# Nine QR columns a sample, factor rounds in the last pass, final rotation by pairs of samples

**Profile.** How to read it: one execution, slowest core, us unless ns; L and a number is a source line. 1 busy time by engine, 2 the same in 40 slices (tenths; PEclk the granted TensorE clock), 3 DMA queues, 4 the chain that set the end, 5 groups by cost and what they waited for, 6 DMA issues and landing times.

```text
span 614.1 us, 15480 instructions
## 1 busy us (share of the span) xinstructions
PE 557.0 (91%) x5265; PEld 469.2 (76%) x5265; DVE 394.8 (64%) x1174; ACT 235.4 (38%) x452; POOL 214.7 (35%) x572
## 2 busy tenths in 40 slices
PE   5888898999999999999998999899989999879997
PEld 3657776988788878887888788878887988669754
DVE  4447755885588658865787478757875786452343
ACT  3201541435443543345334533453346344413121
POOL 3001204444335443533353445344444443222100
PEclk9998867999999999999999999999999999988999
DMA  8757001310331023102310132023201310500012
GB/s 288 268 145 250 12 2 52 87 39 4 87 103 41 2 78 106 46 2 70 107 54 2 62 108 60 2 58 106 67 2 58 107 50 3 164 31 1 0 59 96
DMA packets 31632, 44.23 MB, mean 72 GB/s; under 512 B 5042, under 2 KB 24546, under 8 KB 30962
## 3 DMA queue, kind: packets, MB, share of 16 engines
q1 hardware_dynamic: 29542, 42.49, 22.3%
q10 hardware_dynamic: 2060, 1.34, 0.8%
HBM read 20.13 MB, written 4.52 MB: 40 GB/s over the span
## 4 chain that ended last, share of the span: by engine, by line
PE 50%; DVE 23%; issue 12%; DMA 5%; POOL 5%; ACTq 1%; DVEq 1%; ACT 1%; SPq 1%; POOLq 1%
PE bank L325 46%; DVE rowmax L1380 4%; DVE Pc L1256 4%; DMA q_st<-nm_lo 2%; DVE h L1331 2%; PE bank L498 2%; DVE av L1252 1%; DVE w_j L1250 1%; DMA raw_fc<-in_w_fc 1%; DVE xb L1410 1%; DVE gated L1408 1%; DVE h_lo L1358 1%; PE bank L489 1%; DVE a_j L1263 1%; POOL qs L1063 1%
## 5 line engine op out<-in xcount | busy, mean ns | idle before, releaser
L1380 DVE TENSOR_REDUCE rowmax<-bank 128x2 f32<-128x512 f32 x128 | 85.3, 688 | 11.2 <-PE bank L325 9.8
L325 PE MATMUL bank<-h_hi,wqkv_hi 128*128 128x256 f32 (+2 forms) x445 | 87.7, 295 | 2.4 <-DVE h_hi L1347 2.2
L1061 POOL TENSOR_TENSOR qs<-SR,power 96x1 f32<-96x1 f32 x64 | 36.1, 564 | 135.9 <-ACT SR L899 135.8
L1082 POOL TENSOR_TENSOR g_lo<-g,g_hi 128x256 fp32r<-128x256 f32 x72 | 52.6, 731 | 79.5 <-ACT g_hi L947 78.8
L944 ACT ACTIVATE g<-bank,bfc 128x256 f32<-128x256 f32 x72 | 34.2, 474 | 91.3 <-PE bank L325 91.3
L910 ACT ACTIVATE probs<-bank 128x1024 f32<-128x1024 f32 x64 | 63.3, 1022 | 15.1 <-PE bank L325 14.5
L325 PEld LDWEIGHTS bank<-h_hi,wqkv_hi 128*128 128x128 f32 (+2 forms) x445 | 63.5, 184 | 6.4 <-issue 5.3
L325 PE MATMUL bank<-h_hi,wfc_hi 128*128 128x256 f32 x216 | 61.0, 288 | 3.7 <-DVE h_hi L1362 3.7
L325 PE MATMUL bank<-Pc,a_j 96*96 96x64 f32 x512 | 56.2, 254 | 7.7 <-DVE a_j L1263 5.8
L325 PEld LDWEIGHTS bank<-Pc,a_j 96*96 96x96 f32 x512 | 51.5, 168 | 13.0 <-DVE a_j L1263 8.8
L325 PE MATMUL bank<-k_st,q_st 72*128 72x256 f32 x256 | 56.2, 306 | 5.8 <-DVE rowmax L1380 3.9
(11 more groups left out here) (197 smaller groups left out, 1217.9 us busy)
## 6 DMA issues: line engine op xcount, KB each, us to landing
q_st<-qk_hi SPq DMA_DIRECT2D x32, 90.0 KB
q_st<-qk_lo SPq DMA_DIRECT2D x32, 90.0 KB
k_st<-qk_hi SPq DMA_DIRECT2D x28, 90.0 KB
k_st<-qk_lo SPq DMA_DIRECT2D x28, 90.0 KB
xa<-in_x SPq DMA_DIRECT2D x8, 288.0 KB, 2.9
xb<-in_x SPq DMA_DIRECT2D x8, 288.0 KB, 2.9
gate_bc<-gate_scratch SPq DMA_DIRECT2D x8, 288.0 KB, 3.7
x_scratch<-xb SPq DMA_DIRECT2D x7, 288.0 KB, 2.2
```

Of the source, the lines that this page charges most:

```text
L325: return pe.matmul(out, lhsT, rhs, start=start, stop=stop)
L1061: glink(n, k, 1, pool.tensor_tensor(root_j, SR[:, j], power[0:KP, 0:1], ALU.pow))
L1082: pool.tensor_tensor(g_lo[:, j, :], g32[:, j % NG, :], g_hi[:, j, :].bitcast(f32), ALU.subtract).then_inc(S["glo_out"], 1)
L1380: dve.tensor_reduce(rowmax[:, :, h], bank[:, 4 + h % 2, :].rearrange("p (t m) -> p t m", t=NT), AX.X, ALU.max).then_inc(S["max_out"], 1)
```

**Starting point.**

| | before |
|---|---|
| median of 3 runs | 615.77 us (613.98 to 618.01) |
| profiled execution | 615.88 us, span 614.1 us |
| PE, PEld busy | 557.0 us (91%), 469.2 us (76%) |
| DVE, ACT, POOL busy | 394.8 us (64%), 235.4 us (38%), 214.7 us (35%) |
| chain that ended last | PE 50%, DVE 23%, issue 12%, DMA 5%, POOL 5% |

**Task.**

```python
# B, N, D = 8, 256, 288; H = 16 heads; HID = 4 * D; float32
def layer0(x, t_emb):
    ada = silu(t_emb) @ w_ada + b_ada
    shift_a, scale_a, gate_a, shift_f, scale_f, gate_f = split(ada, 6)
    x = x + gate_a * attn(modulate(ln(x), shift_a, scale_a))   # qkv, softmax, proj
    h = modulate(ln(x), shift_f, scale_f)
    h = gelu(h @ w_fc1 + b_fc1) @ w_fc2 + b_fc2
    return x + gate_f * h

def layer1(x, cond, P, W, b):            # P: 288 x 64
    U, _ = qr(P)
    v = silu(cond) @ W.T + b             # upper triangle of a 64 x 64 skew matrix A, one a sample
    R = expm(A)
    z = x @ U
    return x + (z @ R - z) @ U.T

return layer1(layer0(x, cond), cond, P, W, b)
```

**Patch.** The QR takes nine columns in each of the first seven passes, and the 64th at the start of the last. The fifth column of a pass stands behind the last fc1 tile, before the transposes of the row maxima. In the last pass the factor rounds 0 to 10 take the place of the other columns, between fc1 and max tiles. One round, which makes all eight matrices, is left behind the projection of the last sample. Pairs of samples share the 128 partitions in the final rotation, and the fills of the last MLP are changed.

```diff
-QR_STEPS = R // B
+QR_STEPS = R // (B - 1)
+FIRST_ROWS = {1: 1, 2: 2, 4: 3, 6: 4}
-FACTOR_ROUNDS = 13
+FACTOR_ROUNDS = 12
...
# TensorE, factor rounds
                 elif k > 10:
-                    for q in range(Q4):
-                        b = (k - 11) * Q4 + q
-                        p = slice(b // Q4 * R, (b // Q4 + 1) * R)
-                        last = mm(bank[0:R, 4 + q, 0:D], XT[p, q, :], QT[p, :], True, True)
+                    for b in range(B):
+                        p, q = slice(b // Q4 * R, (b // Q4 + 1) * R), b % Q4
+                        last = mm(bank[b % 2 * R:(b % 2 + 1) * R, 4 + b // 2, 0:D], XT[p, q, :], QT[p, :], True, True)
...
# TensorE, attention of a pass
-                qr(n, 4, 7)
+                if not last_attention:
+                    qr(n, 5, 7)
...
-                qr(n, 5, 7)
-                pv(n, 0)
+                if not last_attention:
+                    qr(n, 6, 7)
+                pv(n, 0, last_attention)
...
# TensorE, max stage of a pass
-                    if j in (2, 4, 6):
+                    if last_attention:
+                        if j >= 2:
+                            factor(2 * j - 6 if j > 3 else j - 2)
+                    elif j in (2, 4, 6):
                         qr(n, j // 2, 7)
+                    elif j == 8:
+                        pe.wait_ge(S["exp_out"], n * PER_SAMPLE_SQ + EXP_ROUNDS)
+                        qr(n, 4, 6)
...
                     if j < FT - 1:
                         max_scores(n, 2 * j + 1)
-                max_transpose(n)
+                        if last_attention and j > 3:
+                            factor(2 * j - 5)
+                if last_attention:
+                    pe.wait_ge(S["fac_out"], FACTOR_ROUNDS - 1)
+                max_transpose(n, 1 if last_attention else 4)
...
# TensorE, first pass
-                if k in (2, 4, 6):
-                    qr(0, k // 2, 7)
+                if k in FIRST_ROWS:
+                    qr(0, FIRST_ROWS[k], 7)
...
# TensorE, the end
-            qr(n, 7, 7)
-            row_used(n, 7)
             proj(n)
-            fill(8, 2)
-            factor(0)
+            factor(FACTOR_ROUNDS - 1)
             fill(20, 2)
+            pe.wait_ge(S["fac_out"], FACTOR_ROUNDS)
             t2(n)
-            factor(1)
+            fill(12, 2)
             fc1(n, 0)
-            fill(6, 5)
-            factor(2)
             pe.wait_ge(S["x2_out"], (n + 1) * NT)
             for j in range(1, FT):
                 fc1(n, j)
-                fill(2, 5)
-                factor(j + 2)
                 if j >= 2:
                     fc2(n, j - 2)
             fc2(n, FT - 2)
-            factor(FT + 2)
             fc2(n, FT - 1)
-            factor(FT + 3)
...
-            def subspace(n):
-                pe.wait_ge(S["x3t_out"], n + 1)
-                pe.wait_ge(S["x3t_rest"], n + 1)
+            def subspace(u):
+                pe.wait_ge(S["x3t_out"], 2 * u + 2)
+                pe.wait_ge(S["x3t_rest"], 2 * u + 2)
+                at_least(pe, S["y_out"], 4 * u)
                 for kb in range(KB):
-                    last = mm(bank[0:R, 4 + n % 2, 0:N], U_q[:, kb, :], x3T[n % 2][:, kb, :], kb == 0, kb == KB - 1)
+                    for f in range(2):
+                        last = mm(bank[f * R:(f + 1) * R, 4, 0:N], U_q[:, kb, :], x3T[f][:, kb, :], kb == 0, kb == KB - 1)
...
-            def rotate(n):
-                pe.wait_ge(S["z_out"], n + 1)
-                at_least(pe, S["y_out"], n * NT)
-                for tt in range(NT):
-                    mm(bank[:, 6 + tt, 0:D], z_sb[n % 2][:, tt * P128:(tt + 1) * P128], rot_out[:, n, :],
-                       True, True).then_inc(S["rot_pe"], 1)
+            def rotate(u):
+                pe.wait_ge(S["z_out"], u + 1)
+                for tt in range(NT):
+                    for f in range(2):
+                        rows = slice(f * R, (f + 1) * R)
+                        mm(bank[:, ROT_BANK[f][tt], 0:D], z_sb[u % 2][rows, tt * P128:(tt + 1) * P128], rot_out[rows, u, :],
+                           True, True).then_inc(S["rot_pe"], 1)
...
-            for n in range(B):
-                subspace(n)
-                if n >= 1:
-                    rotate(n - 1)
-                if n + 2 < B:
-                    x3_turn(n + 2)
-            rotate(B - 1)
+            for u in range(B // 2):
+                subspace(u)
+                if u + 1 < B // 2:
+                    x3_turn(u + 1)
+                rotate(u)
...
# VectorE, max stage of a pass
+                    if last_attention:
+                        if h in (4, 6) or h >= 8:
+                            factor(h - 6 if h >= 8 else h // 2 - 2)
+                    else:
+                        if h in (5, 9, 13):
+                            qr_sign(n, h // 4)
+                        if h in (6, 10, 14):
+                            qr_row(n, h // 4)
...
-                neg_max(n)
+                if last_attention:
+                    factor(FACTOR_ROUNDS - 2)
+                    neg_max(n)
+                else:
+                    qr_sign(n, 4)
+                    neg_max(n)
+                    qr_row(n, 4)
```

More of the change, by code:

```diff
@@ L158, in build @@
         gated = sb("gated", [P128, 2, D])
[L161 to L167, removed]
+        fac = sb("fac", [P128, 2 * D + 9 * R])
+        rot_out = probs[:, 0:2].rearrange("p a b c n -> p (a b c n)")[:, 0:Q4 * D].rearrange("p (b d) -> p b d", b=Q4)
+        U_q = fac[0:KP, 0:KB * R].rearrange("p (a j) -> p a j", a=KB)
+        QT = fac[:, KB * R:KB * R + D]
+        UhT = fac[0:R, KB * R + D:KB * R + 2 * D]
+        Gm, L, LT, ET, UT1, Xq = (fac[0:R, 2 * D + (KB + k) * R:2 * D + (KB + k + 1) * R] for k in range(6))
         dcol = small[0:R, 0:2]
         x3T = (h32[0:KP], g32[0:KP])
-        z_sb = (gated[0:R, 0, 0:N], gated[0:R, 1, 0:N])
+        z_sb = (gated[:, 0, 0:N], gated[:, 1, 0:N])
         x_back = q_st[:].bitcast(f32).rearrange("p h n -> p (h n)")
@@ L202, in build @@
         EXP_ROUNDS = TAYLOR + 2
+        ROT_BANK = ((5, 6), (7, 3))
         block = ctx.enter_context(nc.Block())
@@ L315, in _ @@
             for n in range(B):
-                sp.wait_ge(S["y_out"], (n + 1) * NT)
+                sp.wait_ge(S["y_out"], 4 * (n // 2) + 3 + n % 2)
                 load(t["y"][n], y_sb[n % 2][:], y_stored[n % 2])
@@ L453, in factor @@
                     for kb in range(KB):
-                        last = pe.transpose(bank[0:R, 6, kb * KP:(kb + 1) * KP], V[:, kb, :], ident[0:KP, 0:KP])
+                        last = pe.transpose(bank[0:R, 7, kb * KP:(kb + 1) * KP], V[:, kb, :], ident[0:KP, 0:KP])
                 else:
@@ L458, in factor @@
                     for kb in range(KB):
-                        last = mm(bank[0:R, 6, 0:R], V[:, kb, :], V[:, kb, :], kb == 0, kb == KB - 1)
+                        last = mm(bank[0:R, 7, 0:R], V[:, kb, :], V[:, kb, :], kb == 0, kb == KB - 1)
                 elif k == 2:
-                    last = pe.transpose(bank[0:R, 6, 0:R], L, ident[0:R, 0:R])
+                    last = pe.transpose(bank[0:R, 7, 0:R], L, ident[0:R, 0:R])
                 elif 2 < k < 9:
                     if k < 8:
-                        mm(bank[0:R, 6, 0:R], LT, L, True, True)
-                        last = mm(bank[0:R, 6, R:2 * R], L, LT, True, True)
+                        mm(bank[0:R, 7, 0:R], LT, L, True, True)
+                        last = mm(bank[0:R, 7, R:2 * R], L, LT, True, True)
                     if k > 3:
-                        last = mm(bank[0:R, 6, 2 * R:3 * R], L, ET, True, True)
+                        last = mm(bank[0:R, 7, 2 * R:3 * R], L, ET, True, True)
                 elif k == 9:
-                    last = mm(bank[0:R, 6, 0:R], ET, UT1, True, True)
+                    last = mm(bank[0:R, 7, 0:R], ET, UT1, True, True)
                 elif k == 10:
                     for kb in range(KB):
-                        mm(bank[0:KP, 6, kb * R:(kb + 1) * R], UhT[:, kb * KP:(kb + 1) * KP], Xq, True, True)
+                        mm(bank[0:KP, 7, kb * R:(kb + 1) * R], UhT[:, kb * KP:(kb + 1) * KP], Xq, True, True)
                     for f in range(2):
-                        last = mm(bank[f * R:(f + 1) * R, 7, 0:D], Xq, UhT, True, True)
+                        last = mm(bank[f * R:(f + 1) * R, 7, KB * R:KB * R + D], Xq, UhT, True, True)
                 elif k > 10:
-                    for q in range(Q4):
-                        b = (k - 11) * Q4 + q
-                        p = slice(b // Q4 * R, (b // Q4 + 1) * R)
-                        last = mm(bank[0:R, 4 + q, 0:D], XT[p, q, :], QT[p, :], True, True)
+                    for b in range(B):
+                        p, q = slice(b // Q4 * R, (b // Q4 + 1) * R), b % Q4
+                        last = mm(bank[b % 2 * R:(b % 2 + 1) * R, 4 + b // 2, 0:D], XT[p, q, :], QT[p, :], True, True)
                 last.then_inc(S["fac_pe"], 1)
@@ L487, in transpose_rows @@
```

(198 more changed lines are left out.)

**After the run.** The kernel now needs 4.1% more time.

The changed kernel takes 641.27 us (median of 4, 639.11 to 645.29) against 616.62 us of the kernel before in the same comparison: a ratio of 1.0413, with a 95% interval of 1.0349 to 1.0476. It is 4.1% slower.

The account below looks back on a forecast made before the run. The prediction took TensorE to be busy nearly all the time. Its terms, 11 + 6 + 5 - 4 - 8, summed to 10 us less, about 606 us, with a range of 598 to 614 us.

Parts of the forecast that it names:

- The last MLP without factor rounds and most fills: Last MLP stage: without the factor rounds and most fills, 20 us in place of 31.2 us, 11 us less.
- the 97 matmuls that took 12.06 us: Price basis for the last MLP: taken as like fc1 and fc2 matmuls, so that its 117 need about 15 us.
- Rotation by pairs: Final rotation: overlapping matmuls save about half of both products; a pair takes 5.3 us instead of 6.8, 6 us less.
- the wait for the adds of the pair before: Final rotation: a pair's subspace waits for the previous pair's four adds, so a pair still takes 5.3 us.
- The last attention without four columns: Last attention: loses four QR columns, 0.81 us each on TensorE, with a VectorE chain before the projection; 5 us less.
- Factor rounds in the last max stage: Last max stage: three columns traded for eleven rounds, the last of them serial before the transposes; 4 us more.
- The ninth column: Seven earlier passes: one more column, 0.81 us of TensorE, fc2 and transposes queued behind; 1.2 us each, 8 in all.
- The prediction's way to the other side: Whole kernel: ninth column adds 3 us a pass, factor rounds 9 us to the max stage, pairs gain little; 618 us.

**Why the prediction was wrong.**

The prediction was 606 us (598 to 614), 10 us faster; the kernel became 24.7 us slower. **The main cause is that VectorE stops at every backward branch of its loop for instruction fetch, some 23 us in all.** The change made the loop's body 14 instructions longer and moved its start, and behind each of the five branches VectorE then stood idle for 3.4 to 3.7 us, with instruction packets that start within about 1 us of the branch. With 40 idle instructions (memsets of one element that nothing reads) put ahead of the changed kernel's loop and nothing else changed the stretches were gone and the kernel took 618.4 us; with 4 of them the stretches stayed and it took 639.5 us; and the kernel before, with nothing but 16 such instructions ahead of the loop and 14 in it, rose from 614.9 to 632.8 us.

The prediction's sum had five terms. By the two profiled executions, in which a pass is the time from one pass's negated row maxima to the next one's:

- *The last MLP without factor rounds and most fills, 11 us less.* Right: from its operands to the first transpose of the rotation it took 17.5 us for 29.8, 12.3 less. Its 118 matmuls at near 0.13 us each (65 of them make 8.41 us of the chain), and the tail of gelu, fc2 and adds, are what was counted. The price was read from the wrong place, though: the 97 matmuls that took 12.06 us are no fc1 and fc2 tiles but the products for q, k and v (49), the output projection (16), two QR columns (16) and small broadcasts (16). Their mean of 0.124 us comes near by luck.
- *Rotation by pairs, 6 us less.* Near in this execution: 26.2 us for 31.5, 5.3 less. Two matmuls on separate parts of the array do overlap: in the kernel after

```profile
618.51 1.24 PE L326 MATMUL bank<-probs,gated 64*128 64x288 f32 x8
...
620.98 0.40 PE L326 MATMUL bank<-h,fac 96*64 96x256 f32 x1 [1.24 <-DVE xn L1602]
620.99 0.43 PE L326 MATMUL bank<-g,fac 96*64 96x256 f32 x1
```

  eight instructions of the rotation take 1.24 us, for which four took 1.23 before. And the wait for the adds of the pair before, which the prediction set against it, is there with 1.24 us. But TensorE's clock was 0.98 in this stretch of this execution. In the three other profiled kernels with the same rotation, those with idle instructions ahead of the loop, it was 0.83 to 0.86, and the rotation took 27.7 to 30.6 us: there the pairs saved only 0.9 to 3.8 us. The prediction had no term for the clock.
- *The last attention without four columns, 5 us less.* Right in direction, the size open: 31.7 us for 37.6 from the last negated row maxima to the operands of the last MLP, 5.8 less; in the kernel before with idle instructions alone, which has the four columns here, the same stretch took 35.1 us at a clock of 0.97 instead of 0.91, and against that it is 3.3 less.
- *Factor rounds in the last max stage, 4 us more.* Right: 36.3 us for 32.7 from the statistics of the second norm to the last negated row maxima, 3.6 more, though VectorE was busy for 16.03 of the last 21.6 us where it had been for 18.93.
- *The ninth column, 1.2 us for each of seven passes, 8 us in all.* **This step failed.** It priced the column as 0.81 us of matmuls with a short queue behind them and asked only what the column adds to TensorE; what 14 more instructions do to VectorE's loop it put at nothing. Measured, the step is some 45 us, in three parts:
  - Fetch at the branch. The five passes that follow one took 70.4, 68.7, 68.7, 68.7 and 70.3 us with it, and 64.6 us each in a kernel with 40 idle instructions ahead of the loop (and the first pass's columns in other rounds, which is ahead of the loop): 23.7 us in all. VectorE's idle stretches are 17.4 us together. TensorE's lower clock behind the gap goes with them: it was busy for 60.5 to 62.0 us in a pass where it was for 59.1 without a fetch. How the two add up was not separated.
  - The column itself: five times 2.3, and 1.8 us in the attention ahead of the last max stage, 13.3 us for six passes, nearly twice the estimate. The first pass round the loop took 2.4 us more as well, but in the kernel with the first pass's columns in other rounds it took 75.7 us with its ninth column, as before the change, so these 2.4 us are not shown to be the column's. Each column needs the one before it, so TensorE stands ahead of three of them, 2.65 us in a pass, in addition to the two waits of 0.4 and 0.5 us that it had in a pass of the loop before the change:

```profile
288.14 0.89 PE L326 MATMUL bank<-Pc,a_j 96*96 96x64 f32 x8 [1.10 <-DVE a_j L1266]
...
292.88 0.89 PE L326 MATMUL bank<-Pc,a_j 96*96 96x64 f32 x8 [0.41 <-DVE a_j L1266]
...
298.63 0.89 PE L326 MATMUL bank<-Pc,a_j 96*96 96x64 f32 x8 [1.14 <-DVE a_j L1266]
```

  - The start up to the first pass's negated row maxima: 5.9 us, of which 4.5 are shown to come from the rounds in which its columns stand. They came in neighbouring rounds while ScalarE, which must read each column's row, issued transfers and then split the fc2 weights, and TensorE stood 5.87 us for a column. With the four columns in the exponential's rounds 2, 4, 5 and 6 in place of 1, 2, 4 and 6, and 40 idle instructions ahead of the loop, the kernel took 613.6 us (a ratio of 0.9992 to the kernel before), 4.8 us less than with the idle instructions alone.

By the two profiled executions the terms that save came to 23.4 us where 22 were forecast, so near only with the clocks that these two executions happened to get in the rotation and the last attention; the terms that cost came to 48.8 us where 12 were forecast. The prediction's way to the other side, a ninth column of 3 us a pass and slow factor rounds, named the right place with the wrong mechanism, and at 618 us it ended 23 us short. Even without the fetch the change would have been no gain: 618.4 us, 0.5% above the kernel before.

What is not shown is which code was fetched. That it was the body's start, pushed out by a block fetched near the body's end, is argued from the times of the packets and not shown: the trace does not say what a packet holds. Nor did a run change the body's length alone or, in the kernel before, its place alone.

**What to carry to other kernels.**

In a kernel with a hardware loop, adding instructions to the body is a change of layout as well as of work. Look at the first instruction behind each backward branch: idle time there that nothing releases, together with packets on an instruction queue, points to fetch, and idle instructions ahead of the loop tell whether its place is the cause; 4 were too few here, 40 were enough. When one link of a serial chain is added to a pass, price the whole link, all engines that it visits and what those engines are waiting for at that moment, and not its busy time on one.

**What the runs showed of the hardware.**

Behind a taken branch VectorE stood idle for 2.8 to 3.7 us or for about 0.3 us, and the same body of 271 instructions showed both: five stretches of 3.4 to 3.7 us as it was, five of 3.0 to 3.1 us when shifted by 4 instructions, none when shifted by 40. The packets were of 8 KB, and in the run with the longer loop of the kernel before two of them started 128 instructions apart. The Trainium skill, "Runtime: NRT & Kernel Launch", section "Instruction fetch mechanics", says that a taken branch whose target lies outside the current window of two pages forces a fetch before execution goes on, and that prefetch is sequential. The idle 3.4 us with its packets agrees with the first; no run here shows the size of the window. The same section gives pages of 16 KiB or 256 instructions, and for queue 14 the runs show another size: packets of 8 KB. The section gives such stalls as one reason why kernels prefer full unrolling; that was not tried here.
